# A GNN and FFN block: the last four weight splits wait for low parts, and checks of weights move behind low parts

## The chip, the cores and the metric

The kernel runs on one core of a Trainium2 chip. The metric is the device time of one execution in microseconds. Before the change it is 387.78 us, the median of three runs (387.66 to 388.58).

## The reference, cut to what matters

The block takes 384 nodes with 1024 features. It normalises them, runs a graph attention with 16 heads over 12288 typed edges, adds the result to the input, normalises again, and runs a gated FFN whose weights are ternary (-1, 0, 1) with a scale for each output. The change lies in the FFN alone:

```python
def _L0_ffn_ref(x, w1_w, w1_s, w2_w, w2_s, h1_w, h1_s, h2_w, h2_s, w3_w, w3_s):
    h = silu(tlin(x, w1_w, w1_s)) * tlin(x, w2_w, w2_s)      # 1024 -> 512, gate
    h = gelu(tlin(h, h1_w, h1_s), approximate=False)         # 512 -> 512
    h = gelu(tlin(h, h2_w, h2_s), approximate=False)         # 512 -> 512
    return tlin(h, w3_w, w3_s)                               # 512 -> 1024, added to x
```

with tlin(x, w, s) = (x @ w.T) * s, all in float32.

## The kernel before

Each float32 operand of a matmul is split in two numbers of a narrower type: a high part, which ScalarE writes as a rounded copy, and a low part, which is the operand less its high part. A product is the sum of up to three passes: high by high, high by low and low by high.

Weights come in units of 128 x 1024 through two rings of four buffers each (`stage`, `w_hi`, `w_lo`, and the same names with `_b`); `ffn_ring(u)` tells which ring a unit uses. The FFN has 16 units, numbered from `U_F1` = 56: eight for the gate (w1 and w2 in turn), two for h1 (64, 65), two for h2 (66, 67), and four for w3 (68 to 71, `U_W3` = 68). ScalarE writes their high parts (L659, counted by `ffn_hi`). VectorE writes the first three units' low parts, and GpSimd the other thirteen (L494, counted by `ffn_lo`), one after another as their high parts come.

As the FFN's weights are ternary, their low parts are usually zero, and the kernel finds out at run time whether they are. For each unit, VectorE's `check` (L1088) reduces the low part to its largest magnitude, one per partition, in a column of `inexact`. For each pair of units, numbered q, TensorE's `sum_lows(q)` (L1383) adds these up over the partitions, VectorE's `flag(q)` (L1094) turns the sum into an integer, and TensorE's `where_inexact(q, ...)` reads that integer into a register and runs the passes with the weights' low part only where it isn't zero. `sum_lows(q)` waits until 2q+2 checks are done. SP's loads of later units into the rings also wait for checks: the loads of the last four wait for checks 5 to 8.

The activations of the hidden layers are 12 tiles of 128 x 384, numbered n: 0 to 3 come from the gate, 4 to 7 from the first GELU layer, 8 to 11 from the second. For each, ScalarE writes the high part (`hidden_hi`, L679), and VectorE the low part (`hidden_lo`, L1129, counted by `f_lo`): a subtraction whose two inputs and whose output are all in SBUF. TensorE's products for the next layer wait for the low parts tile by tile (L1425, through `ready`); ScalarE's GELU of tile n waits for `f_lo` to reach n-1, since `ffn_g` has two buffers (L697). TensorE runs three of the four inner steps of a layer's first two tiles ahead of their last steps, so the last step waits for the newest low part.

The output layer (`out_part`, L1460) makes two halves of 512 columns from three node tiles each. The first half uses w3 units 0 and 1, the second units 2 and 3. VectorE multiplies each result by the scale (L1152) and adds the input (L1155); SP stores it.

All order on an engine is written by hand: each engine has its own program and runs it in that order, and semaphores tie the engines together. Before the change, VectorE's program around the FFN reads, with `check` numbers as units:

```python
            for j in range(4):
                check(U_F1 + RING + 2 * j)
                flag(j + 1)
                ...                          # ffn_h, tile j of the gate (L1136)
                check(U_F1 + RING + 2 * j + 1)
                hidden_lo(j)
            for n in range(4, 12):
                if n < 8:
                    check(U_W3 + n - 4)
                if n in (7, 11):
                    flag(5 + (n - 7) // 4)
                hidden_lo(n)
            flag(7)
```

Of the kernel before, what the change touches and what calls it, by code (L numbers as in the profile page):

```python
# [60 lines left out]
U_IV, U_Q, U_AT, U_WO, U_F1, U_H1, U_W3, UNITS = 8, 16, 32, 48, 56, 64, 68, 72  # L61
# [11 lines left out]
def gnn_ffn(nc, x_in, edge_turns, edge_types, etw, weights, cols, bo, w3_s, table, out):  # L73

    table_nat = table[0:TABLES * CELLS].rearrange("(t s p m) one -> p t s (m one)", t=TABLES, p=P, m=NODES)
    with ExitStack() as ctx:
        def sem(name):
            return ctx.enter_context(nc.semaphore(name))
# [206 lines left out]
        f_lo = sem("f_lo")  # L285
# [10 lines left out]
        def f32(ap):  # L296
            return ap.bitcast(F32)
# [4 lines left out]
        def flag_cell(q):  # L302

            b = 6 if q == 0 else 4 if q < FFN_UNITS // 2 - 1 else 0
            return bank[b][0:1, q:q + 1]

        def ffn_ring(u):

            return ((stage_b, w_hi_b, w_lo_b), (stage, w_hi, w_lo))[(u - U_F1) // RING % 2]

        def ffn_act(n):

            return (f_in_hi[:, n], f_in_lo[:, n]) if n < 8 else (w3_in_hi[:, n - 8], w3_in_lo[:, n - 8])
# [83 lines left out]
        def _(pool):  # L397
# [93 lines left out]
            for u in range(U_F1 + DVE_LOWS, UNITS):  # L491
                st, hi, lo = ffn_ring(u)
                pool.wait_ge(ffn_hi, u - U_F1 + 1)
                pool.tensor_tensor(lo[:, u % RING], st[:, u % RING], f32(hi[:, u % RING]), ALU.subtract).then_inc(ffn_lo, 1)  # L494


# [206 lines left out]
        def _(dve):  # L703
# [377 lines left out]
            def check(u):  # L1081

                n = u - U_F1
                if n < DVE_LOWS:
                    dve.wait_ge(ffn_own, n + 1)
                else:
                    dve.wait_ge(ffn_lo, n - DVE_LOWS + 1)
                nc.vector.tensor_reduce(inexact[:, n:n + 1], f32(ffn_ring(u)[2][:, n % RING]), AX.X, ALU.max,  # L1088
                                        apply_absolute_value=True).then_inc(checked, 1)

            def flag(q):

                dve.wait_ge(summed, q + 1)
                nc.vector.tensor_scalar(flags[0:1, q:q + 1], flag_cell(q), 0.0, None, ALU.is_gt).then_inc(flag_ready, 1)  # L1094
# [30 lines left out]
            def hidden_lo(n):  # L1125
                src = ffn_h if n < 4 else ffn_g
                dve.wait_ge(f_hi, n + 1)
                hi, lo = ffn_act(n)
                nc.vector.tensor_tensor(lo, src[:, n % 2], f32(hi), ALU.subtract).then_inc(f_lo, 1)  # L1129
# [4 lines that stand above are left out]
                dve.wait_ge(f_act, j + 1)  # L1134
                dve.wait_ge(unit_used, U_F1 + 2 * j + 2 + 1)
                nc.vector.scalar_tensor_tensor(out=ffn_h[:, j % 2], in0=bank[2 * (j % 2) + 1][:, 0:NODES],  # L1136
                                               scalar=col[:, C_S2 + j:C_S2 + j + 1], in1=ffn_g[:, j % 2],
                                               op0=ALU.mult, op1=ALU.mult).then_inc(f_mul, 1)
                check(U_F1 + RING + 2 * j + 1)
                hidden_lo(j)  # L1140
            for n in range(4, 12):
                if n < 8:
                    check(U_W3 + n - 4)
                if n in (7, 11):
                    flag(5 + (n - 7) // 4)
                hidden_lo(n)
            flag(7)
            dve.wait_ge(w3s_in, 16)
            for n in range(2 * NT):
                h, s = n // NT, n % NT  # L1150
                dve.wait_ge(tok_done, 8 + n + 1)
                nc.vector.tensor_tensor(yt[:, n], bank[5 - 3 * h + s][:], rowvec[:, h * HALF:(h + 1) * HALF],  # L1152
                                        ALU.mult).then_inc(y_mul, 1)
                dve.wait_ge(y_mul, n + 1)
                nc.vector.tensor_tensor(yt[:, n], yt[:, n], xs[:, s, h * HALF:(h + 1) * HALF], ALU.add).then_inc(y_ready, 1)  # L1155

# [2 lines left out]
        def _(pe):  # L1159
# [219 lines left out]
            def sum_lows(q):  # L1379

                pe.wait_ge(checked, 2 * q + 2)
                for n in range(2):
                    last = nc.tensor.matmul(flag_cell(q), inexact[:, 2 * q + n:2 * q + n + 1], ones[:], start=n == 0,  # L1383
                                            stop=n == 1, skip_group_check=True)
                last.then_inc(summed, 1)

            def where_inexact(q, products):

                pe.wait_ge(flag_ready, q + 1)
                count = pe.value_load(flags[0:1, q:q + 1])  # L1390
                with pe.If(count != 0):
                    products()
# [13 lines left out]
            def ffn_tile(u, offset, kt, acts, a0, dst, parts, ready, sums=()):  # L1406

                _, hi, lo = ffn_ring(u)

                def columns(k):  # L1410
                    return slice(offset + k * P, offset + (k + 1) * P)

                def low():
                    for k in range(kt):
                        nc.tensor.matmul(dst[:, 0:NODES], lo[:, u % RING, columns(k)], acts[0][:, a0 + k],
                                         start=False, stop=False)

                for k in parts:
                    pe.wait_ge(ready[0], ready[1] + k)
                    for m in range(2):  # L1420
                        if k == kt - 1 and m == 1:
                            for q in sums:
                                sum_lows(q)
                            where_inexact((u - U_F1) // 2, low)
                        last = nc.tensor.matmul(dst[:, 0:NODES], hi[:, u % RING, columns(k)], acts[m][:, a0 + k],  # L1425
                                                start=k == 0 and m == 0, stop=k == kt - 1 and m == 1)
                return last

            for j in range(4):
                for n in range(2):  # L1430
                    u = U_F1 + 2 * j + n
# [23 lines left out]
            def out_part(h, s, pair, k2, m):  # L1455

                u = U_W3 + 2 * h + pair
                _, hi, lo = ffn_ring(u)
                a, w = ((w3_in_hi, hi), (w3_in_lo, hi), (w3_in_hi, lo))[m]
                return nc.tensor.matmul(bank[5 - 3 * h + s][:], a[:, 2 * pair + k2, s * P:(s + 1) * P],  # L1460
                                        w[:, u % RING, k2 * HALF:(k2 + 1) * HALF],
                                        start=pair == k2 == m == 0, stop=pair == k2 == m == 1)

            def out_low(h):
                def products():
                    for s in range(NT):
                        for pair in range(2):
                            for k2 in range(2):
                                out_part(h, s, pair, k2, 2)
                return products  # L1470
# [5 lines left out]
                    for m in range(2):  # L1476
                        out_part(0, s, 0, k2, m)
            pe.wait_ge(f_lo, 12)
            sum_lows(7)
            where_inexact(6, out_low(0))  # L1480
            for s in range(NT):
                for k2 in range(2):
                    for m in range(2):
                        last = out_part(0, s, 1, k2, m)
                last.then_inc(tok_done, 1)

            pe.wait_ge(ffn_hi, FFN_UNITS)
            for s in range(NT):
# [80 lines left out]
```

## Time and profile before

| | |
|---|---|
| median of three runs | 387.78 us |
| the profiled execution's own time | 387.5 us |
| its span (first to last instruction) | 385.7 us |
| mean granted TensorE clock | 0.980 of full speed |
| TensorE matmul busy | 360.6 us (93%) |
| VectorE busy | 303.2 us (79%) |
| ScalarE busy | 210.1 us (54%) |
| GpSimd busy | 194.9 us (51%) |

An engine's busy time is the sum over its instructions; the engines work beside each other, so the shares don't add up to the span. A timeline's row is one instruction, or several of a kind in a row ("x4"), with its start, its duration, engine, line, output and inputs, and in brackets how long the engine was idle before it and what ended that. The chain of waits goes back from the last instruction to what released it, step by step, and is shown in order of time. The granted clock is given as a share of 2.4 GHz.

### The profile page before, as it was taken

What the parts mean: (1) busy time and instruction counts of PE and PEld (TensorE: products, weight loads), DVE (VectorE), ACT (ScalarE), POOL (GpSimd) and SP (SyncE); (2) the same over time, 40 slices, a digit from 0 to 9 for tenths busy, and PEclk for the clock granted to TensorE, in tenths of its full rate; (3) what the DMA queues carried; (4) which work ended last, traced back from release to release, by engine and by line L of the source; (5) the groups of instructions that cost most, each with busy time, mean ns of one, the idle gap of its engine ahead of it and who ended that gap; (6) DMA issues with size and microseconds to landing.
All of it is one profiled execution on the core that took longest, in us unless ns stands there. A gap on an engine that the chain in (4) does not pass through costs nothing.

```text
span 385.7 us, 6191 instructions
## 1 busy us (share of the span) xinstructions
PE 360.6 (93%) x1970; PEld 332.2 (86%) x1970; DVE 303.2 (79%) x831; ACT 210.1 (54%) x372; POOL 194.9 (51%) x174
## 2 busy tenths in 40 slices
PE   5799999999999999988699999999898998999795
PEld 5699988889999999987698898898886886898674
DVE  3998789878988995689687697886976788777736
ACT  2873443333424424434787788788875743864540
POOL 8736777777777676403244333432350100999300
PEclk9699999999999999999899999999999999899999
DMA  6956345433333333783931341333327352250004
GB/s 237 405 200 164 122 153 173 157 109 111 109 110 111 109 116 117 244 248 42 269 100 56 116 126 60 95 96 110 97 66 314 112 174 98 93 181 2 2 2 163
DMA packets 19277, 51.78 MB, mean 134 GB/s; under 512 B 5104, under 2 KB 6736, under 8 KB 19248
## 3 DMA queue, kind: packets, MB, share of 16 engines
q1 hardware_dynamic: 14832, 46.98, 36.6%
q0 software_dynamic: 3984, 3.98, 4.9%
q10 hardware_dynamic: 432, 0.44, 0.3%
q8 instruction: 17, 0.28, 0.3%
q14 instruction: 12, 0.10, 0.1%
HBM read 44.27 MB, written 3.98 MB: 125 GB/s over the span
## 4 chain that ended last, share of the span: by engine, by line
PE 64%; DVE 17%; ACT 7%; issue 7%; DMA 3%; DVEq 1%; ACTq 0%
PE bank L1191 27%; PE bank L1205 14%; PE bank L1425 8%; PE bank L1311 4%; DVE prob L983 3%; PE bank L1460 3%; DMA k_lo<-k_lo 2%; PE bank L1301 2%; ACT prob L602 2%; DVE k_lo L963 2%; PE bank L1288 2%; PE bank L1258 2%; ACT w_hi L505 2%; ACT q L596 2%; DVE stats L718 2%
## 5 line engine op out<-in xcount | busy, mean ns | idle before, releaser
L458 POOL DMA_INDIRECT table<-evalue,cell x90 | 98.6, 1095 | 38.6 <-issue 22.9
L505 ACT ACTIVATE w_hi<-stage 128x1024 fp32r<-128x1024 f32 x56 | 59.0, 1056 | 18.9 <-PE bank L1205 17.8
L475 POOL TENSOR_TENSOR w_lo<-stage,w_hi 128x1024 fp32r<-128x1024 f32 x14 | 33.6, 2398 | 62.5 <-ACT w_hi L505 62.5
L1191 PE MATMUL bank<-xt_hi,w_hi 128*128 128x384 f32 x184 | 61.6, 335 | 0.0
L1191 PE MATMUL bank<-xt_lo,w_hi 128*128 128x384 f32 x184 | 61.5, 334 | 0.0
L1191 PE MATMUL bank<-xt_hi,w_lo 128*128 128x384 f32 x184 | 61.5, 334 | 0.0
L709 DVE TENSOR_TENSOR w_lo<-stage,w_hi 128x1024 fp32r<-128x1024 f32 x39 | 46.6, 1196 | 6.0 <-ACT w_hi L505 6.0
L549 ACT ACTIVATE qk_hi<-bank,col 128x384 fp32r<-128x384 f32 x24 | 14.0, 582 | 62.9 <-PE bank L1191 62.9
L1191 PE MATMUL bank<-qk_hi,w_lo 128*128 128x384 f32 x128 | 43.5, 340 | 0.0
L1191 PE MATMUL bank<-qk_hi,w_hi 128*128 128x384 f32 x128 | 43.4, 339 | 0.0
L1191 PE MATMUL bank<-qk_lo,w_hi 128*128 128x384 f32 x128 | 42.9, 335 | 0.0
L999 DVE TENSOR_TENSOR pt_lo<-bank,pt_hi 128x384 fp32r<-128x384 f32 x48 | 24.4, 549 | 21.2 <-ACT pt_hi L608 21.2
L602 ACT ACTIVATE prob<-prob,negmax 128x384 f32<-128x384 f32 x48 | 29.2, 611 | 17.0 <-DVE negmax L983 16.8
L1191 PEld LDWEIGHTS bank<-xt_hi,w_hi 128*128 128x128 f32 x184 | 34.5, 188 | 0.1
L1191 PEld LDWEIGHTS bank<-xt_lo,w_hi 128*128 128x128 f32 x184 | 34.5, 188 | 0.0
L1191 PEld LDWEIGHTS bank<-xt_hi,w_lo 128*128 128x128 f32 x184 | 34.5, 188 | 0.0
L821 DVE SCALAR_TENSOR_TENSOR junk<-rows,codes,later 128x128 bf16<-128x128 f32 x90 | 26.8, 349 | 0.0
L878 DVE SCALAR_TENSOR_TENSOR qk_lo<-bank,col,qk_hi 128x384 fp32r<-128x384 f32 x24 | 14.8, 616 | 14.1 <-ACT qk_hi L549 14.1
L494 POOL TENSOR_TENSOR w_lo_b<-stage_b,w_hi_b 128x1024 fp32r<-128x1024 f32 x5 | 12.5, 2524 | 26.3 <-DVE xn L754 26.3
L983 DVE CUSTOM_DVE_ANT_0 prob<-bank,mask 128x384 f32<-128x384 f32 x48 | 24.6, 546 | 0.5 <-PE bank L1288 0.3
L1311 PE MATMUL bank<-pt_hi,v 128*128 128x384 f32 x48 | 19.4, 404 | 6.0 <-DVE pt_lo L999 6.0
L1191 PEld LDWEIGHTS bank<-qk_hi,w_hi 128*128 128x128 f32 x128 | 24.1, 188 | 0.0
(166 smaller groups left out, 899.4 us busy)
## 6 DMA issues: line engine op xcount, KB each, us to landing
stage<-in_weights SPq DMA_DIRECT2D x64, 512.0 KB, 3.3
stage_b<-in_weights SPq DMA_DIRECT2D x8, 512.0 KB, 5.1
table<-zeros SPq DMA_DIRECT2D x4, 576.0 KB, 12.0
over<-table POOLq DMA_DIRECT2D x6, 384.0 KB, 6.5
xs<-in_x SPq DMA_DIRECT2D x3, 512.0 KB, 5.6
k_hi<-k_hi SPq DMA_DIRECT2D x8, 192.0 KB, 4.5
k_lo<-k_lo SPq DMA_DIRECT2D x8, 192.0 KB, 4.9
xs<-in_bo POOLq DMA_DIRECT2D x3, 512.0 KB, 11.0
```

The source lines that it names most:

```text
L458: pool.indirect_dma_start(out=table, out_offset=bass.IndirectOffsetOnAxis(ap=cell[:, t:t + 1], axis=0), in_=evalue[:, t:t + 1], in_offset= ...
L475: pool.tensor_tensor(w_lo[:, slot], stage[:, slot], f32(w_hi[:, slot]), ALU.subtract).then_inc(lo_ready, 1)
L505: nc.scalar.activation(w_hi[:, slot], stage[:, slot], ACT.Copy).then_inc(hi_ready, 1)
L602: nc.scalar.activation(prob[:, hh, s], prob[:, hh, s], ACT.Exp, scale=-1.0, bias=negmax[:, hh, s:s + 1], accum_out=psums[:, hh, s:s + 1]). ...
L709: nc.vector.tensor_tensor(w_lo[:, slot], stage[:, slot], f32(w_hi[:, slot]), ALU.subtract).then_inc(lo_ready, 1)
L821: nc.vector.scalar_tensor_tensor(out=out_d, in0=rows[:, p % 2, TURNS * d:TURNS * to], scalar=codes[:, TURNS * t:TURNS * t + 1], in1=later[ ...
L983: nc.vector.tensor_tensor_reduce(prob[:, hh, s], bank[2 + s][:, 0:NODES], mask8[:, s], -SCALE, 3e38, ALU.add, ALU.min, negmax[:, hh, s:s + ...
L999: nc.vector.tensor_tensor(pt_lo[:, m], bank[PROB_BANKS[hh][m]][:, 0:NODES], f32(pt_hi[:, m]), ALU.subtract).then_inc(pt_l, 1)
L1191: last = nc.tensor.matmul(dst[:, 0:NODES], wp[:, slot, w], ap[:, a0 + k], start=n == 0, stop=n == last_n)
L1205: last = nc.tensor.matmul(dst[:], ap[:, a0 + k, a], wp[:, slot, c], start=k == 0 and m == 0, stop=k == 2 * pairs - 1 and m == 2)
L1311: last = nc.tensor.matmul(bank[7][:, 0:NODES], v2[:, m, h], pt[:, m], start=m == 0 and n == 0, stop=m == NT - 1 and n == 1)
L1425: last = nc.tensor.matmul(dst[:, 0:NODES], hi[:, u % RING, columns(k)], acts[m][:, a0 + k], start=k == 0 and m == 0, stop=k == kt - 1 and ...
```

## The change

GpSimd waits, ahead of the split of the first w3 unit, until the low parts of tiles 0 to 3 are done. On VectorE, the low part of tile 3 goes ahead of the check of unit 11 of the FFN (h2's second). The four checks of w3 units, which stood ahead of the low parts of tiles 4 to 7, move: two stand behind the low part of tile 7, two behind that of tile 11. Flag 7 moves behind the second output multiply, and on TensorE its sum moves behind the second node tile of the first half.

```diff
             for u in range(U_F1 + DVE_LOWS, UNITS):
                 st, hi, lo = ffn_ring(u)
                 pool.wait_ge(ffn_hi, u - U_F1 + 1)
+                if u == U_W3:
+                    pool.wait_ge(f_lo, 4)
                 pool.tensor_tensor(lo[:, u % RING], st[:, u % RING], f32(hi[:, u % RING]), ALU.subtract).then_inc(ffn_lo, 1)
...
+                if j == 3:
+                    hidden_lo(j)
                 check(U_F1 + RING + 2 * j + 1)
-                hidden_lo(j)
+                if j < 3:
+                    hidden_lo(j)
             for n in range(4, 12):
-                if n < 8:
-                    check(U_W3 + n - 4)
                 if n in (7, 11):
                     flag(5 + (n - 7) // 4)
                 hidden_lo(n)
-            flag(7)
+                if n == 7:
+                    check(U_W3)
+                    check(U_W3 + 1)
+            check(U_W3 + 2)
+            check(U_W3 + 3)
             dve.wait_ge(w3s_in, 16)
             for n in range(2 * NT):
                 h, s = n // NT, n % NT
                 dve.wait_ge(tok_done, 8 + n + 1)
                 nc.vector.tensor_tensor(yt[:, n], bank[5 - 3 * h + s][:], rowvec[:, h * HALF:(h + 1) * HALF],
                                         ALU.mult).then_inc(y_mul, 1)
+                if n == 1:
+                    flag(7)
                 dve.wait_ge(y_mul, n + 1)
...
             pe.wait_ge(f_lo, 12)
-            sum_lows(7)
             where_inexact(6, out_low(0))
             for s in range(NT):
                 for k2 in range(2):
                     for m in range(2):
                         last = out_part(0, s, 1, k2, m)
                 last.then_inc(tok_done, 1)
+                if s == 1:
+                    sum_lows(7)
```

## Rows read from the trace of the kernel before

**Rows 1.** Chain of waits, 330 to 386 us: start us, us, what.

```profile
336.36 5.75 PE bank L1425 x32
...
356.34 1.15 DVE f_in_lo L1129
...
357.63 0.41 PE bank L1425
...
360.48 1.13 DVE inexact L1088
...
363.21 0.48 DVE f_in_lo L1129
...
363.73 1.66 PE bank L1425 x8
...
370.46 2.74 PE bank L1460 x12
...
373.37 8.40 PE bank L1460 x36
```

**Rows 2.** Timeline of VectorE, 325 to 386 us: start us, us, instruction.

```profile
344.43 0.65 DVE L1129 TENSOR_TENSOR f_in_lo<-ffn_h,f_in_hi 128x384 fp32r<-128x384 f32 x1
...
350.33 2.11 DVE L1129 TENSOR_TENSOR f_in_lo<-ffn_h,f_in_hi 128x384 fp32r<-128x384 f32 x1
...
356.25 1.23 DVE L1129 TENSOR_TENSOR f_in_lo<-ffn_h,f_in_hi 128x384 fp32r<-128x384 f32 x1
...
359.92 0.56 DVE L1129 TENSOR_TENSOR f_in_lo<-ffn_g,f_in_hi 128x384 fp32r<-128x384 f32 x1 [1.31 <-ACT f_in_hi L679]
...
364.78 0.53 DVE L1129 TENSOR_TENSOR f_in_lo<-ffn_g,f_in_hi 128x384 fp32r<-128x384 f32 x1
367.76 0.56 DVE L1129 TENSOR_TENSOR w_in_lo<-ffn_g,w_in_hi 128x384 fp32r<-128x384 f32 x1 [2.44 <-ACT w_in_hi L679]
...
371.67 0.56 DVE L1129 TENSOR_TENSOR w_in_lo<-ffn_g,w_in_hi 128x384 fp32r<-128x384 f32 x1 [1.15 <-ACT w_in_hi L679]
...
374.61 0.69 DVE L1152 TENSOR_TENSOR yt<-bank,rowvec 128x512 f32<-128x512 f32 x1 [1.05 <-PE bank L1460]
```

**Rows 3.** Timeline of GpSimd, 349 to 360 us, the last four splits.

```profile
349.64 2.39 POOL L494 TENSOR_TENSOR w_lo<-stage,w_hi 128x1024 fp32r<-128x1024 f32 x1
352.00 2.71 POOL L494 TENSOR_TENSOR w_lo<-stage,w_hi 128x1024 fp32r<-128x1024 f32 x1
354.67 2.40 POOL L494 TENSOR_TENSOR w_lo<-stage,w_hi 128x1024 fp32r<-128x1024 f32 x1
357.01 2.70 POOL L494 TENSOR_TENSOR w_lo<-stage,w_hi 128x1024 fp32r<-128x1024 f32 x1
```

**Rows 4.** Timeline of ScalarE, 355 to 359 us, around the first GELU.

```profile
355.25 0.53 ACT L679 ACTIVATE f_in_hi<-ffn_h 128x384 fp32r<-128x384 f32 x1 [2.33 <-DVE ffn_h L1136]
...
356.74 1.28 ACT L697 ACT_TABLE_LOAD   x1
358.75 0.58 ACT L697 ACTIVATE ffn_g<-bank,col 128x384 f32<-128x384 f32 x1 [0.73 <-PE bank L1425]
```

**Rows 5.** Timeline of TensorE, 330 to 377 us.

```profile
330.67 0.53 PE L1425 MATMUL bank<-xt_hi,w_hi_b 128*128 128x384 f32 x1
330.99 0.53 PE L1425 MATMUL bank<-xt_lo,w_hi_b 128*128 128x384 f32 x1
...
358.27 0.44 PE L1425 MATMUL bank<-f_in_lo,w_hi_b 128*128 128x384 f32 x1 [0.23 <-issue]
...
376.84 0.39 PE L1460 MATMUL bank<-w_hi,w_in_lo 128*128 128x512 f32 x1
```

**Rows 6.** Busy time of the engines by stretch, PEclk the granted clock, 326 to 333 us.

```profile
326.00:328.00 2.00, 0.85 (x8) 0.62 (x7) 1.60 (x6) 0.30 (x1) 0.18 (x1) 1.00 0.00 0
...
329.00:329.50 0.50, 0.50 (x3) 0.40 (x4) 0.50 (x2) 0.50 (x2) 0.50 (x1) 0.91 0.00 0
...
332.50:333.00 0.50, 0.50 (x3) 0.50 (x3) 0.50 (x1) 0.48 (x2) 0.50 (x2) 0.68 0.00 0
```

## The prediction

> **What bounds the kernel now.** I read the chain of waits over the last 60 us first, then the timelines of VectorE, GpSimd, ScalarE and TensorE over the same stretch, then the granted clock. The chain [rows 1] shows where the end is made. Through the gate projections it is TensorE alone (32 matmuls in 5.75 us, 0.18 each). Behind them it hops: the low part of tile 3 ends at 357.49, TensorE picks it up at 357.63, the first GELU comes at 358.75 [rows 4], and checks of weights, 1.13 us each, stand on the chain between low parts, as at 360.48. The low part of tile 6 ends at 363.69 and releases TensorE at 363.73. In the output layer TensorE is dense to 381.77; a multiply, an add and the last store follow. So the change acts on a stretch that is on the path, from 355 to 367 us, and what it gains or loses there goes to the end one to one.
>
> Two things set this stretch. The first is the order on VectorE: a low part behind a check comes 1.13 us late. The second is on VectorE's timeline [rows 2]: the same operation, a 128x384 subtract with both operands in SBUF, takes 0.56 us at 359.92 but 2.11 and 1.23 us at 350.33 and 356.25. GpSimd's timeline [rows 3] explains it: the 128x1024 splits then running end at 349.64+2.39 = 352.03 and 354.67+2.40 = 357.07, and those low parts end at 352.44 and 357.48, 0.41 us after. A low part that meets a split waits for that split's end, and the next split records 2.71 instead of 2.40 us. After 359.71 GpSimd has nothing left, and every later low part takes about 0.55.
>
> **The change, part by part.** Times are on the profiled execution's axis (387.5 us, its span 385.7); the median of the timed runs, 387.78, is 0.28 above it, which I add at the end.
>
> *Low part 3 goes ahead of the check, and GpSimd is idle for it.* ScalarE writes its high part from 355.25 for 0.53 us [rows 4], so it starts at 355.80 and, at 0.56, ends at 356.36 instead of 357.49: 1.13 us sooner. TensorE could finish tile 4 at 357.6. But the GELU's table load, 356.74 to 358.02 [rows 4], is late next, so the first GELU moves only from 358.75 to 358.04: 0.71 us gained. Low part 4, at 359.92 before, is now wanted at 359.21.
>
> *The added wait.* Queued behind it on GpSimd are the four w3 splits; VectorE's four w3 checks wait for them, and nothing else does. They leave 349.64 to 359.71 and start when low part 3 is done: 356.46 with a pickup of 0.1 us (TensorE's was 0.14). Starts lie 2.36 us apart undisturbed (349.64 to 352.00) and 2.67 with a low part in between (352.00 to 354.67). Split 1 runs to 358.86; split 2, from 358.82, to 361.22. Low part 4 arrives at 359.21, inside split 2, and ends at 361.22+0.41 = 361.6 (360.48 before). Split 3, from 361.18 with 2.71, ends at 363.9; low part 5 goes behind it, 364.3. Split 4 ends at 366.5, low part 6 at 366.95 (363.69 before), and low part 7, with a flag between, at 367.5 (365.3 before). The splits used to collide with two low parts, one of them hidden under dense matmuls; now they meet four that TensorE stands waiting for. The bounds: none of the four waits (rival 3), or all wait as above; the two rows that met a split in its middle are nearest, so I take the waits.
>
> The one step that no row shows is who goes first when a split and a second low part both wait. I take the alternation just used. If low part 5 follows low part 4 directly, low part 6 ends near 364.8, but split 4 then comes in under the flag and low part 7 still ends near 367.5, so the end hardly differs.
>
> The Trainium skill's page "SBUF — State Buffer", section "Who interferes with whom", says that a VectorE instruction with two SBUF inputs and a GpSimd instruction that reads SBUF exclude each other, and that the one issued first keeps the shared port for its whole length. Rows 2 and 3 agree as far as they go (the 2.11 us at 350.33). By that rule split 3, waiting since 361.2, would go ahead of low part 5, which is the emptier stretch for TensorE; taken as certain, it would move some 0.1 of chance from rival 1 to the forecast, whose 391.6 would stay.
>
> *What TensorE makes of it.* Released at 367.0 instead of 363.73 (+3.27), it has 28 matmuls to the output layer. At full clock these are 28 x 0.18, with the flag sum's 0.17 (373.20 to 373.37) and 0.3 for the last one's tail: 5.5 us. Before it took 6.73 (363.73 to 370.46 [rows 1]), because it waited again for low part 7 and for flags to be read (357.63 [rows 1] to 358.27 [rows 5] is such a read: 0.64 where 0.18 is normal). These waits now lie behind queued matmuls. The output layer starts 3.27-1.23 = 2.04 us later, at 372.5.
>
> *The clock.* From 361.5 to 367.0 TensorE would have four matmuls. In the trace of before it had a thin stretch of transposes (0.85 of 2 us busy from 326 to 328); the granted clock fell from 2.4 to 1.2 GHz at about 329.4, although matmuls were running again, and was back by about 332.8 [rows 6]. In the low stretch matmuls stand 0.32 us apart (330.67 to 330.99 [rows 5]) against 0.18. The new stretch is longer and emptier than the one that cost the clock, so I expect the fall: 3.4 us of dense work at 0.32 instead of 0.18 lose 3.4 x (1 - 0.18/0.32) = 1.5 us. Bounds: 0 (it holds) and 1.9 (4.3 us of dense work fall into it). I take 1.5.
>
> *The checks that moved.* Those of w3 units 0 and 1 now stand behind low part 7, 367.5 to 369.8. Low part 8 came 4.0 us after TensorE's release (363.73 to 367.76 [rows 2]); some 0.8 of that are waits that drop out, so it is wanted at 370.2 and the checks cost nothing, with 0.4 us of cover. Checks 2 and 3 stand behind low part 11 with 2.26 us; before, 2.4 us lay between its end (372.23) and the first output multiply (374.61 [rows 2]), which can now come 0.17 us sooner. Cost 0 to 0.1. SP's weight loads hang on checks up to the eighth, all ahead of what moved.
>
> *Flag 7 and its sum.* The sum leaves the spot ahead of the second pair (0.17 us) and stands behind the second node tile: nothing on balance. The flag stands behind the second output multiply, three operations of 0.69 from 374.61: 376.65, less that 0.17. TensorE wants to go on at 376.84 [rows 5] and needs 0.14 to see the flag and 0.46 to read it: 377.1, and the flag's own time. Cost 0.3, between 0 (the read hides) and 0.6.
>
> **Sum.** +2.0 (low parts behind the splits, the 0.71 gained already in it) + 1.5 (clock) + 0.3 (flag 7) = +3.8: 391.3 for an execution like the profiled one, 391.6 as a median.
>
> **The rivals.**
> 1. *Blocked, but the clock holds.* +2.0+0.3 = +2.3: 390.1. For it: the four matmuls break the gap, and if low part 5 follows low part 4 directly, eight more run near 365 to 366. Against: [rows 6].
> 2. *Low parts win every contest they can*: 4 and 5 pass together (362.1), 6 and 7 together ahead of split 4. Then low part 7 ends at 365.4, as before, and only flag 7 is left: +0.3, 388.1, no change. For it: a low part does get in between two splits [rows 2, 3]. Against: the flag between 6 and 7 lets split 4 in.
> 3. *Faster: the splits don't hold up low parts 4 to 7.* Then the GELUs run at ScalarE's pace from 358.04, low part 6 ends at 361.9, and the output layer starts at 362.0+5.5 = 367.5, 3.0 us sooner; with flag 7 it is -2.7: 385.1. It decides at low part 4: if that ends by 359.8 while split 2 runs, this is the case. For it: the low part at 344.43 took only 0.65 us [rows 2]. Against: that one came where one split ended (the two others came into the middle of one and waited it out).
> 4. *The change doesn't do what it says*: the new wait is already met when the splits come up. Excluded by times: split 1 could go at 349.64, and low part 3 ends at 356.36.
>
> **How the numbers follow.** Forecast (blocked, clock falls) 0.48; rival 1, 0.25; rival 2, 0.12; rival 3, 0.15; rival 4 none. A difference under 0.3% (1.2 us) can't be told from none here. So slower 0.73, the same 0.12, faster 0.15. The range leaves out rival 3 and little else: from 387.6 (rival 2 with flag 7 nearly free) to 392.4 (clock loss 1.9, flag 0.6, checks 0.1). The forecast's own range is 390.8 to 392.4.
>
> **What would show it.** In the changed kernel's timelines: low parts 2 and 3 at 0.56 us; the table load right ahead of the first GELU; GpSimd's last four splits from low part 3's end for some 10 us, with low parts 4, 5 and 6 each ending 0.4 us behind a split; a granted clock of 0.50 for about 3 us around low part 7; a TensorE gap ahead of the second matmul of the output's second half. Low part 4 at 0.56 us would prove the forecast wrong at its root; a clock of 1.00 throughout takes 1.5 us off it.

## The result, and the profile after

The changed kernel takes 393.03 us (median of 4 runs, 391.26 to 394.06), the kernel before on the same chip 387.82 (387.66 to 388.58): a ratio of 1.012, 95% interval 1.0097 to 1.0143 (the two medians alone give 1.013). It is slower, as forecast, but by about 1.4 us more than forecast, and 0.6 us above the top of the range. The profiled execution took 393.5 us, with a span of 391.7.

VectorE's timeline after, which answers to [rows 2] (start us, duration us, instruction; in brackets the idle time ahead of it and what ended that):

```profile
356.57 0.56 DVE L1131 TENSOR_TENSOR f_in_lo<-ffn_h,f_in_hi 128x384 fp32r<-128x384 f32 x1 [0.59 <-ACT f_in_hi L681]
...
359.97 2.45 DVE L1131 TENSOR_TENSOR f_in_lo<-ffn_g,f_in_hi 128x384 fp32r<-128x384 f32 x1 [1.71 <-ACT f_in_hi L681]
362.34 2.70 DVE L1131 TENSOR_TENSOR f_in_lo<-ffn_g,f_in_hi 128x384 fp32r<-128x384 f32 x1
364.97 2.70 DVE L1131 TENSOR_TENSOR f_in_lo<-ffn_g,f_in_hi 128x384 fp32r<-128x384 f32 x1
...
367.66 0.54 DVE L1131 TENSOR_TENSOR f_in_lo<-ffn_g,f_in_hi 128x384 fp32r<-128x384 f32 x1
368.13 2.33 DVE L1090 TENSOR_REDUCE inexact<-w_lo 128x1 f32<-128x1024 f32 x2
372.50 0.56 DVE L1131 TENSOR_TENSOR w_in_lo<-ffn_g,w_in_hi 128x384 fp32r<-128x384 f32 x1 [2.05 <-ACT w_in_hi L681]
...
381.55 0.14 DVE L1096 TENSOR_SCALAR flags<-bank 1x1 int32<-1x1 f32 x1
```

The low part of tile 3 is down from 1.23 to 0.56 us. The three behind it, which took about 0.55 us before, take 2.45, 2.70 and 2.70. GpSimd's timeline gives the cause; it answers to [rows 3] (the four splits together, then, from narrower windows, the second and third, and the fourth):

```profile
357.27 9.98 POOL L496 TENSOR_TENSOR w_lo<-stage,w_hi 128x1024 fp32r<-128x1024 f32 x4 [6.62 <-DVE f_in_lo L1131]
...
359.62 5.02 POOL L496 TENSOR_TENSOR w_lo<-stage,w_hi 128x1024 fp32r<-128x1024 f32 x2
...
364.59 2.67 POOL L496 TENSOR_TENSOR w_lo<-stage,w_hi 128x1024 fp32r<-128x1024 f32 x1
```

The four splits start when low part 3 lets them and run until 367.25, over exactly the stretch in which low parts 4, 5 and 6 are wanted. The third split ends at 364.64 and low part 5 at 365.04; the fourth ends at 367.26 and low part 6 at 367.67: each low part ends 0.4 us behind a split. ScalarE, answering to [rows 4], has its table load directly ahead of the first GELU:

```profile
357.51 1.28 ACT L699 ACT_TABLE_LOAD   x1
358.80 0.58 ACT L699 ACTIVATE ffn_g<-bank,col 128x384 f32<-128x384 f32 x1
```

The chain of waits, answering to [rows 1] (start us, us, what), now runs through VectorE for 7.71 us where before it took TensorE, checks and low parts in turn:

```profile
359.97 7.71 DVE f_in_lo L1131 x3
...
367.73 7.42 PE bank L1434 x27
...
375.69 4.57 PE bank L1469 x20
...
382.25 0.46 issue
382.71 5.07 PE bank L1469 x21
```

Two things stand here that cost more than I had forecast. The 27 pieces of TensorE work behind the release take 7.42 us. And 0.46 us of issue stands inside the output layer, which had no such piece before. The windows explain the first (us, then busy time of PE, PEld, DVE, ACT and POOL, the granted clock, DMA), answering to [rows 6]:

```profile
363.00:364.00 1.00, 0.16 (x1) 0.00 (x0) 1.00 (x1) 0.62 (x2) 1.00 (x1) 1.00 0.00 0
364.00:365.00 1.00, 0.00 (x0) 0.00 (x0) 1.00 (x2) 0.00 (x0) 1.00 (x2) 1.00 0.00 0
365.00:366.00 1.00, 0.62 (x2) 0.30 (x2) 1.00 (x2) 0.83 (x2) 1.00 (x1) 1.00 0.00 0
366.00:367.00 1.00, 0.00 (x0) 0.00 (x0) 1.00 (x1) 0.28 (x1) 1.00 (x1) 0.65 0.00 0
...
369.00:370.00 1.00, 1.00 (x5) 1.00 (x4) 1.00 (x2) 0.00 (x0) 0.00 (x0) 0.50 0.00 0
...
373.00:374.00 1.00, 1.00 (x7) 1.00 (x7) 0.53 (x2) 0.53 (x2) 0.00 (x0) 0.93 0.00 0
```

TensorE does almost nothing from 363 to 367.7. The granted clock falls from 2.4 to 1.2 GHz in the 367th microsecond (0.65 there is a mean of full and half), stays at 0.50 although TensorE is dense from 367.73, and is back in the 374th. TensorE's timeline shows the second (answering to [rows 5]):

```profile
367.73 0.69 PE L1434 MATMUL bank<-f_in_hi,w_hi_b 128*128 128x384 f32 x1 [2.01 <-DVE f_in_lo L1131]
...
375.52 0.39 PE L1469 MATMUL bank<-w_hi,w_in_hi 128*128 128x512 f32 x1
...
381.39 0.86 PE L1469 MATMUL bank<-w_hi,w_in_hi 128*128 128x512 f32 x3
382.71 0.51 PE L1469 MATMUL bank<-w_hi,w_in_lo 128*128 128x512 f32 x1 [0.46 <-issue]
```

Three matmuls stand 0.23 us apart from 381.39, so the next is due at 382.07; it starts at 382.71, 0.64 late, behind the read of flag 7, which VectorE finished writing at 381.69.

### Four terms

To compare traces I count from one event that nothing in the change can move: the start of VectorE's multiply for gate tile 3 (354.60 before, 355.36 after). The columns are us from there, but the third, which is the output layer's first matmul start to its last; the total ends with the last add on VectorE.

| profiled execution | low part 7 ends | output layer starts | output layer | total |
|---|---|---|---|---|
| before | 10.71 | 15.70 | 11.08 | 28.62 |
| changed | 12.84 | 20.16 | 11.86 | 33.86 |
| e1_no_wait | 11.34 | 16.35 | 11.83 | 30.03 |
| e2_wait_only | 14.39 | 20.46 | 11.08 | 33.38 |
| e3_fill | 12.91 | 17.93 | 11.82 | 31.59 |
| e4_changed_again | 12.83 | 19.67 | 11.85 | 33.36 |
| e5_flag_early | 12.81 | 20.26 | 11.59 | 33.69 |
| e6_no_wait_flag_early | 10.04 | 15.03 | 11.58 | 28.45 |
| e7_held_clock | 10.10 | 15.11 | 11.61 | 28.57 |
| e8_memset | 8.71 | 13.71 | 11.83 | 27.38 |
| e9_spread | 8.72 | 13.72 | 11.08 | 26.64 |
| e10_spread_no_wait | 9.99 | 14.99 | 11.09 | 27.92 |

In the eight traces in which the granted clock was 1.00 from low part 7 on, the output layer starts 4.99 to 5.02 us after low part 7's end. In the changed kernel's two traces and e5's it takes 7.32, 6.84 (e4) and 7.45 us (e5): 2.3, 1.8 and 2.4 more, behind a clock of 1.2 GHz.

The spans differ by 391.7 - 385.7 = 6.0 us. Of this 0.76 lies ahead of the event (354.60 to 355.36), where the change does not act; most of it arises from 185 to 195 us, where the granted clock of these two executions differs:

```profile
185.00:190.00 5.00, 3.41 (x16) 3.35 (x16) 1.66 (x4) 2.57 (x7) 2.36 (x1) 0.66 1.08 265
```

is the kernel before, and the next two windows are the changed one:

```profile
185.00:190.00 5.00, 3.49 (x13) 3.43 (x14) 1.58 (x4) 2.58 (x6) 2.36 (x1) 0.54 1.09 236
190.00:195.00 5.00, 5.00 (x26) 5.00 (x25) 4.24 (x12) 3.78 (x7) 0.55 (x1) 0.78 0.59 171
```

Over the 12 traces of this study the event falls anywhere from 354.07 to 357.62, so this part is variation and no effect of the change. The other 5.24 us (33.86 - 28.62) are the change's: 2.23 for the later start of the output layer at full clock (17.93 in e3_fill, below, against 15.70), 2.23 for the clock (20.16 - 17.93), and 0.78 in the output layer (11.86 - 11.08).

### The profile page after: what moved, and what is told of

The parts are those of the page before. It is cut to its first block, busy times and chain, and to the rows that moved or that the text cites. A ratio compares the mean times of both kernels' runs of the same rounds, so it can differ in the third digit from the quotient of the medians.

```text
span 391.7 us, 6192 instructions
## 1 busy us (share of the span) xinstructions
PE 363.4 (93%) x1970; PEld 333.4 (85%) x1970; DVE 307.7 (79%) x831; ACT 210.3 (54%) x372; POOL 194.8 (50%) x174
## 4 chain that ended last, share of the span: by engine, by line
PE 65%; DVE 15%; ACT 7%; issue 6%; DMA 4%; DVEq 1%; SPq 0%; ACTq 0%
PE bank L1200 27%; PE bank L1214 14%; PE bank L1434 8%; PE bank L1320 4%; DVE prob L985 3%; PE bank L1469 3%; DMA stage<-in_weights 2%; PE bank L1297 2%; DMA k_lo<-k_lo 2%; PE bank L1310 2%; DVE f_in_lo L1131 2%; DVE k_lo L965 2%; PE bank L1267 2%; ACT w_hi L507 2%; ACT prob L604 2%
## 5 line engine op out<-in xcount | busy, mean ns | idle before, releaser
L1200 PEld LDWEIGHTS bank<-qk_hi,w_lo 128*128 128x128 f32 x128 | 24.3, 190 | 0.0
```

The costliest lines, as they stand in the source:

```text
L1200: last = nc.tensor.matmul(dst[:, 0:NODES], wp[:, slot, w], ap[:, a0 + k], start=n == 0, stop=n == last_n)
```

## The experiments

My theory after the result: the wait puts the splits onto three low parts that TensorE stands waiting for (A); TensorE's empty stretch then costs the clock; and the read of flag 7, which comes too soon after the flag is written, holds TensorE up. Two rivals: the moved checks and flags make the loss, not the wait (B); or a busy GpSimd holds VectorE up whatever it does, so that its reading of SBUF is not the point (C).

The ratios are to the kernel before, timed beside each group of runs on the same chip: 388.34 us beside e1 to e4 (17 runs), 387.89 beside e5 to e8 (29 runs), 388.08 beside e9 and e10 (17 runs).

### e1_no_wait: the change without its wait

```diff
-                if u == U_W3:
-                    pool.wait_ge(f_lo, 4)
```

> The changed kernel without GpSimd's wait; VectorE's and TensorE's moved steps stay. Theory A (the wait costs, by moving four splits onto low parts 4 to 7, and TensorE's clock falls in the gap): splits run again for 10 us from about 350 to 360, low part 3 meets one and ends no sooner than before, low parts 4 to 7 take 0.56 us each; the output layer starts about 1 us sooner than in the kernel before, the clock stays at 1.00 there, and flag 7's late place costs 0.7: 387.5 us, between 386.9 and 388.2. Theory B (the moved checks, sum and flag cost, not the wait): 392 to 393, as the changed kernel.

Measured: 388.52 us (10 runs, 387.58 to 391.01), ratio 1.0004 (0.9982 to 1.0026). What is left of the change makes no difference that can be measured, so the wait is what makes the changed kernel slow. VectorE's timeline, first and second low part of the stretch:

```profile
356.47 1.66 DVE L1129 TENSOR_TENSOR f_in_lo<-ffn_h,f_in_hi 128x384 fp32r<-128x384 f32 x1 [0.59 <-ACT f_in_hi L679]
...
360.57 0.56 DVE L1129 TENSOR_TENSOR f_in_lo<-ffn_g,f_in_hi 128x384 fp32r<-128x384 f32 x1 [1.31 <-ACT f_in_hi L679]
```

Low part 3 meets a split again, in its middle, and takes 1.66 us; the later ones take 0.56. So the move ahead of the check is worth its 1.13 us only if GpSimd is idle then. The time came out 0.3 us above the range on record. The late flag was in that range (0.7 expected, 11.83 - 11.08 = 0.75 measured); the clock was not: expected to hold, it fell in this profile:

```profile
357.00:358.00 1.00, 0.24 (x2) 0.00 (x0) 1.00 (x1) 0.98 (x2) 1.00 (x2) 1.00 0.00 0
358.00:359.00 1.00, 0.50 (x2) 0.27 (x2) 1.00 (x2) 0.69 (x1) 1.00 (x1) 1.00 0.00 0
359.00:360.00 1.00, 0.85 (x4) 0.53 (x5) 0.26 (x1) 0.58 (x1) 1.00 (x1) 1.00 0.00 0
...
361.00:362.00 1.00, 1.00 (x5) 1.00 (x4) 0.53 (x2) 0.53 (x2) 0.00 (x0) 0.50 0.08 16
```

TensorE was thin from 357 to 360, with 1.03 us idle ahead of the matmul that waits for low part 3, and the clock was at 1.2 GHz by 361. Such a stretch does not always cost the clock: in e10 (below) the same three microseconds were thinner still, busy for 0.14, 0.41 and 0.83, and it stayed at 1.00:

```profile
358.00:359.00 1.00, 0.41 (x1) 0.19 (x1) 1.00 (x2) 0.59 (x1) 0.00 (x0) 1.00 0.00 0
```

### e2_wait_only: the kernel before, with only the wait added

```diff
                 pool.wait_ge(ffn_hi, u - U_F1 + 1)
+                if u == U_W3:
+                    pool.wait_ge(f_lo, 4)
```

> The kernel before with GpSimd's wait alone; checks, flag 7 and its sum stay where they were. Theory A: checks of w3 units, which stand ahead of low parts 4 to 7, now also wait for the late splits, and low parts behind them collide with the next split: low part 7 ends about 3.5 us later than before, the clock falls for 3 to 7 us, output layer 5 to 6 us later: 393.5 us, 392 to 395. Theory B: within 1 us of 387.8.

Measured: 392.68 us (4 runs, 391.62 to 393.88), ratio 1.0103 (1.0062 to 1.0144), inside the range. With e1, rival B falls: the wait alone costs as much as the whole change, the moves alone nothing that can be measured. Here the checks stand between the low parts, and VectorE waits for the splits in them:

```profile
360.43 1.22 DVE L1090 TENSOR_REDUCE inexact<-w_lo 128x1 f32<-128x1024 f32 x1 [2.54 <-POOL w_lo L496]
361.57 1.59 DVE L1131 TENSOR_TENSOR f_in_lo<-ffn_g,f_in_hi 128x384 fp32r<-128x384 f32 x1
```

2.54 us idle for the split, a check of 1.22, then a low part that meets the next split. That makes low part 7 1.55 us later than in the changed kernel (14.39 against 12.84), so moving the checks away does help once the wait is there. Its output layer takes 11.08 us: flag 7 is where it was before.

### e3_fill and e4_changed_again: TensorE kept at work in the hole

```diff
                 for k in parts:
+                    if u == U_H1 + 2 and offset == 0 and k in (1, 2):
+                        for _ in range(8 + k):
+                            nc.tensor.matmul(bank[5][:, 0:NODES], w_hi_b[:, 0, 0:P],
+                                             f_in_hi[:, 0], start=True, stop=True)
                     pe.wait_ge(ready[0], ready[1] + k)
```

e3 is the changed kernel with these 19 matmuls into a bank that nothing reads; e4 is the changed kernel itself, once more, on the same chip.

> The changed kernel with 9 and 10 idle matmuls (results not used) put on TensorE where it waits for low parts 5 and 6. Theory A: low parts as in the changed kernel (2.4 to 2.7 us each), granted clock 1.00 from there to the last matmul, the 28 matmuls ahead of the output layer back at 0.17 to 0.18 us, so 2.3 to 2.5 us less than the changed kernel: 390.5, 390.0 to 391.0, with less spread between runs. Rival (the clock falls for another reason than this gap, or its fall doesn't set the end): 392 to 393.5.

> The changed kernel again, beside the others on the same chip. If the length of the low-clock stretch differs from execution to execution, times spread over 391 to 394 us and go down as the mean granted clock goes up; median 392.8. If the spread was that of the first day: within 0.5 us of each other.

Measured: e3 391.27 us (8 runs, 390.12 to 391.9), ratio 1.0066 (1.0049 to 1.0084); e4 393.02 (4 runs, 392.98 to 394.76), ratio 1.0131 (1.0093 to 1.017). TensorE's timeline and a window of e3:

```profile
366.24 1.91 PE L1430 MATMUL bank<-f_in_hi,w_hi_b 128*128 128x384 f32 x10
...
368.46 0.45 PE L1437 MATMUL bank<-f_in_hi,w_hi_b 128*128 128x384 f32 x1 [0.31 <-DVE f_in_lo L1131]
```

```profile
367.00:370.00 3.00, 2.69 (x16) 2.37 (x15) 3.00 (x5) 0.00 (x0) 0.99 (x1) 1.00 0.00 0
```

The clock holds, low part 7 ends where it does in the changed kernel (12.91 and 12.84), and the output layer starts 2.23 us sooner than in the first profile of the changed kernel and 1.74 sooner than in e4's. The medians differ by 1.75 us. So the clock's part is shown by its removal, and it is 1.7 to 2.2 us. e3's time lies 0.3 us above the range on record: the gain was put at 2.3 to 2.5 and came out smaller, because I took it from one profile: in e4 the clock fell about a microsecond earlier against the release than in the first trace, and so less of its low stretch lay in dense work. Two expectations failed. e4's times do not go down as the mean clock goes up: 392.98 us came at the lowest mean clock (0.969), 394.76 at 0.972. And e3's runs spread as widely as e4's, over 1.8 us each.

### e5_flag_early: flag 7 ahead of the output multiplies

```diff
             check(U_W3 + 3)
+            flag(7)
             dve.wait_ge(w3s_in, 16)
 ...
-                if n == 1:
-                    flag(7)
 ...
-                if s == 1:
+                if s == 0:
                     sum_lows(7)
```

> The changed kernel, but flag 7's sum stands behind the first node tile and flag 7 ahead of the first output multiply. If flag 7's place costs what the trace of the changed kernel shows (11.9 us from the first to the last matmul of the output layer where it was 11.1), that stretch goes back to 11.1 to 11.5 (up to 0.4 of it a wait for the last two checks), and TensorE's gap ahead of the second matmul of the second half is gone. If the 0.8 us come from the moved checks alone, the stretch stays at 11.9. The low parts and the clock's fall as in the changed kernel.

Measured: one run, 395.51 us, too few for a verdict. Its event lies at 357.62, 2.3 us later than in the first trace of the changed kernel and ahead of anything changed, so the total says nothing; the output layer does: 11.59 us instead of 11.86, just above the 11.5 on record. The gap ahead of the second half's matmul is gone, and another has come, in TensorE's timeline:

```profile
382.12 0.24 PE L1391 MATMUL bank<-ones,inexact 128*1 128x1 f32 x4 [0.41 <-DVE inexact L1090]
```

The flag's sum now waits 0.41 us for the last of the four checks. So the early flag needs the checks out of its way, which e9 gives it.

### e6_no_wait_flag_early: e1 and e5 together

> Without GpSimd's wait and with flag 7 early. Theory A: the checks' move alone is worth about 1.0 us ahead of the output layer, and the flag costs nothing or 0.4: 387.2 us, 386.6 to 387.8, a little faster than the kernel before or the same, with a spread of 1 to 3 us from the clock. Theory B (the checks' move gives nothing): 387.8 to 388.5.

Measured: 387.81 us (12 runs, 385.88 to 389.17), ratio 0.9993 (0.9975 to 1.001). No difference that can be measured, and the time lies where the ranges of the two theories meet (387.8), so it does not decide between them. In the trace, with the clock at 1.00 there, the output layer starts 0.67 us sooner than before (15.03 against 15.70) and takes 0.50 longer (11.58, as in e5): what the moved checks gain, the flag's wait takes back.

### e7_held_clock: e6 with TensorE filled at two thin places

```diff
+                    if n == 1 and s == 1:
+                        pe.wait_ge(ffn_hi, 1)
+                        for _ in range(12):
+                            nc.tensor.matmul(bank[5][:, NODES:HALF], w_hi_b[:, 0, 0:P],
+                                             w_hi_b[:, 0, 0:P], start=True, stop=True)
 ...
+                    if u == U_H1 and offset == 0 and k == 3:
+                        for _ in range(6):
+                            nc.tensor.matmul(bank[5][:, 0:NODES], w_hi_b[:, 0, 0:P],
+                                             f_in_hi[:, 0], start=True, stop=True)
```

> The run without wait and with flag 7 early, plus idle matmuls (results not used): 12 small ones between the last two node tiles of the second normalisation's transposes, 6 ahead of the wait for low part 3. If thin stretches of TensorE take the clock, its low stretches at the gate projections and in the hidden layers are gone or rarer, which is worth 0 to 1.5 us each: 386.2 us, 385.5 to 387.2, and less spread than without. If not, as the run without them, 387.2.

Measured: 388.01 us (12 runs, 386.98 to 389.5), ratio 1.0003 (0.9989 to 1.0017). The expected gain (386.2) did not come. It decides little: the trace of e6, without the filling, already had no low stretch behind 200 us, so there was nothing in it to win.

### e8_memset: the same GpSimd time, but nothing read

```diff
-                pool.tensor_tensor(lo[:, u % RING], st[:, u % RING], f32(hi[:, u % RING]), ALU.subtract).then_inc(ffn_lo, 1)
+                if u < U_W3:
+                    pool.tensor_tensor(lo[:, u % RING], ...).then_inc(ffn_lo, 1)
+                else:
+                    pool.memset(yt[:, u - U_W3], 0.0)
+                    pool.memset(f32(lo[:, u % RING]), 0.0).then_inc(ffn_lo, 1)
```

It leaves the low parts of w3's weights out.

> The changed kernel with the four late splits replaced, each by two memsets of 512 and 1024 columns, which read no SBUF (left out: the low parts of w3; zeros are written). They run from low part 3's end for about 6 us and so beside low parts 4 to 6. If a split holds a low part up because both read SBUF through one port, low parts 4 to 7 take 0.56 us beside the memsets, the output layer starts 2.5 to 3 us sooner than in the kernel before, less 0.8 for flag 7: 386, 385.3 to 387.5. If any GpSimd work on SBUF holds it up, low parts 4 to 6 take 0.8 to 1.5 us and the time is 388 to 390.

Measured: 386.79 us (10 runs, 385.94 to 387.56), ratio 0.9961 (0.9946 to 0.9977). GpSimd's timeline, and VectorE's beside it:

```profile
360.20 0.53 POOL L499 MEMSET yt<- 128x512 f32 x1
360.67 0.96 POOL L500 MEMSET w_lo<- 128x1024 f32 x1
```

```profile
360.20 0.56 DVE L1135 TENSOR_TENSOR f_in_lo<-ffn_g,f_in_hi 128x384 fp32r<-128x384 f32 x1 [1.71 <-ACT f_in_hi L685]
361.23 0.56 DVE L1135 TENSOR_TENSOR f_in_lo<-ffn_g,f_in_hi 128x384 fp32r<-128x384 f32 x1 [0.48 <-ACT f_in_hi L685]
```

GpSimd is busy without a break from 357.48 to 363.0, and the low parts take 0.56 us all the same. C falls: a busy GpSimd that writes SBUF does not hold them up. What the memsets leave out is the splits' reading of SBUF. That agrees with the Trainium skill's page "SBUF — State Buffer", section "Who interferes with whom": a VectorE instruction with two SBUF inputs contends with a GpSimd instruction that reads SBUF, not with one that only writes it. The memsets last 5.5 us, not the splits' 9.98, but low parts 4 to 6 all fall beside them; without the contention low part 7 ends 12.84 - 8.71 = 4.1 us sooner. The output layer starts 1.99 us sooner than in the kernel before (13.71 against 15.70), not the 2.5 to 3 on record, because the chain there no longer hangs on low parts: from 358.15 to 369.46 it is TensorE's own work, but for 0.53 us of issue.

### e9_spread and e10_spread_no_wait: a version made of what held

```diff
-            for u in range(U_F1 + DVE_LOWS, UNITS):
+            for u in range(U_F1 + DVE_LOWS, UNITS - 1):
 ...
-                if u == U_W3:
+                if u == U_W3 + 2:
                     pool.wait_ge(f_lo, 4)
 ...
+            check(U_W3)
             for n in range(4, 12):
 ...
                 if n == 7:
-                    check(U_W3)
                     check(U_W3 + 1)
-            check(U_W3 + 2)
+                    check(U_W3 + 2)
+                if n == 10:
+                    ffn_split_lo(U_W3 + 3)
             check(U_W3 + 3)
+            flag(7)
 ...
```

e9 takes e5's kernel. GpSimd does two of the four splits at once, the third behind low part 3, and VectorE the fourth in a free stretch behind low part 10. One check goes ahead of low part 4. e10 is e9 without the wait.

> A version made of what held: low part 3 ahead of the check, but GpSimd's wait stands ahead of the third w3 split alone (it runs from low part 3's end and is over before low part 4), VectorE makes the fourth w3 split itself between low parts 10 and 11, the checks stand in VectorE's idle stretches (one ahead of low part 4, two behind low part 7, one behind low part 11), flag 7 ahead of the first output multiply. Theory A: low parts 3 to 7 all take 0.56 us, the output layer starts 2.5 to 3 us sooner than in the kernel before and keeps its 11.1 us: 385.4, 384.9 to 386.4. If low part 4 still meets the third split (it would have to start 0.35 us late): 387 to 388.

> The same without any wait on GpSimd: its third w3 split runs when its high part comes, so low part 3 meets it and ends 1.1 to 1.3 us later than in the run with the wait, the GELU follows TensorE instead of the table load, 0.7 us later; everything behind as in that run. Theory A (a wait is worth as much as the meeting that it moves away): 0.5 to 0.9 us over that run, 386.1, 385.6 to 387.2. If meetings did not matter there: the same time as that run.

Measured: e9 385.85 us (6 runs, 384.9 to 387.27), ratio 0.9947 (0.9927 to 0.9967); e10 387.08 (12 runs, 386.38 to 388.79), ratio 0.9973 (0.9959 to 0.9988). Both beat the kernel before, e9 by 0.5%. VectorE's timeline of e9, and GpSimd's third split:

```profile
355.29 0.56 DVE L1131 TENSOR_TENSOR f_in_lo<-ffn_h,f_in_hi 128x384 fp32r<-128x384 f32 x1 [0.59 <-ACT f_in_hi L681]
...
358.69 0.56 DVE L1131 TENSOR_TENSOR f_in_lo<-ffn_g,f_in_hi 128x384 fp32r<-128x384 f32 x1 [0.59 <-ACT f_in_hi L681]
...
367.88 1.22 DVE L1080 TENSOR_TENSOR w_lo<-stage,w_hi 128x1024 fp32r<-128x1024 f32 x1
...
371.83 0.15 DVE L1096 TENSOR_SCALAR flags<-bank 1x1 int32<-1x1 f32 x1 [0.98 <-PE bank L1393]
```

```profile
355.99 2.38 POOL L496 TENSOR_TENSOR w_lo<-stage,w_hi 128x1024 fp32r<-128x1024 f32 x1 [1.84 <-DVE f_in_lo L1131]
```

One split fits between low parts 3 and 4 (355.99 + 2.38 = 358.37, and low part 4 comes at 358.69), four do not. The fourth costs VectorE 1.22 us in a place where it had time, and flag 7, ahead of the output multiplies and not held up by checks, brings the output layer back to 11.08 us. In e10 low part 3 meets the third split, and the GELU then comes late behind TensorE:

```profile
356.37 1.86 DVE L1129 TENSOR_TENSOR f_in_lo<-ffn_h,f_in_hi 128x384 fp32r<-128x384 f32 x1 [0.59 <-ACT f_in_hi L679]
```

```profile
359.51 0.58 ACT L697 ACTIVATE ffn_g<-bank,col 128x384 f32<-128x384 f32 x1 [0.92 <-PE bank L1433]
```

1.86 - 0.56 = 1.3 us, which is the totals' difference (27.92 - 26.64) and close to that of the medians (1.2). Both are more than was on record (0.5 to 0.9): the GELU comes 0.9 us later, not 0.7. In e9 the output layer starts 1.98 us sooner than before, where 2.5 to 3 were expected; the time lies inside its range. So the wait is worth having for one split, and ruins the stretch for four.

## Why the prediction was wrong

*Mechanism.* The likeliest case came: blocked, and the clock falls. Low part 3 took 0.56 us; the table load became the limit ahead of the GELU, as the 0.71 us of gain assumed; the splits ran for 9.98 us ("some 10 us"). The splits met three low parts, not the four named; by the working's own times the last split ends ahead of low part 7. The alternation that no row had shown came, and TensorE was released at 367.73; the forecast's 367.0 on its own axis, moved by the 0.76 that lies ahead of the change, is 367.76. Split 3 waited behind low part 4, low part 5 behind split 3, and so on, each holding until the other was through: that is also the rule of the Trainium skill's "SBUF — State Buffer", section "Who interferes with whom" (the one issued first keeps the shared port for its whole instruction), and the 2.45, 2.70 and 2.70 us agree.

*What TensorE makes of it*, +2.04: measured 2.23 with the clock held (e3). 0.2 off, most of it a reading: I took 370.46, from the chain, as the output layer's start, where its first matmul starts at 370.30 in TensorE's timeline.

*The clock*, 1.5 with 1.9 at most: this is the step that failed, and with it the price of flag 7 below. It measured 2.23 in the first trace and 1.74 in e4's. I took the 3.4 us of the low stretch in [rows 6] for the length of any low stretch. In the changed kernel it lasted from about 366.3 to 373.1, and 5.3 us of dense work (367.73 to 373.0) fell into it, by the working's own formula 5.3 x (1 - 0.18/0.32) = 2.3. The upper bound of 1.9 allowed for 4.3 us of dense work at half clock; e4 stays inside it, the first trace does not. It rested on the same single stretch, and so was no bound. The trace of the kernel before had shown a longer one, with 5.6 us of TensorE's work in it, which I did not use (windows as in [rows 6]; the clock is low from 12.0 to 18.8):

```profile
12.00:13.00 1.00, 0.00 (x0) 0.00 (x0) 0.86 (x6) 0.96 (x3) 0.84 (x4) 0.50 1.03 409
13.00:14.00 1.00, 0.79 (x4) 0.80 (x5) 0.93 (x3) 1.00 (x3) 1.00 (x3) 0.50 1.05 415
14.00:18.00 4.00, 4.00 (x18) 3.85 (x17) 3.96 (x10) 3.38 (x8) 3.56 (x5) 0.50 1.05 397
18.00:19.00 1.00, 1.00 (x5) 1.00 (x5) 1.00 (x3) 0.98 (x3) 0.00 (x0) 0.60 1.07 401
```

In the 12 traces every low stretch that was over before the output layer's end lasted 3.4 or 6.8 us: 3.4 in [rows 6] and in e1 (360.7 to 364.1), 6.8 near low part 7 in the first trace, e2, e4 (365.2 to 372.0) and e5. In [rows 6] and e1 TensorE's dense work was already running when the clock fell; in the other four over 1 us of idle time still lay ahead of it. What sets the length is open, as no run varied that alone.

*Flag 7*, 0.3 with 0.6 at most: measured 0.78, and 0.74 to 0.77 in e1, e3, e4 and e8, so it lies outside its bounds in every trace that has the flag there. I forecast 0.14 us until TensorE sees the flag and 0.46 for its read, from [rows 5]. From the flag's end at 381.69 to the next matmul's start at 382.71 there is 1.02 us, where I had 0.60. That makes this matmul 0.64 late, and 0.12 more comes with its own length (0.51 instead of 0.39). The place of the flag is shown to be the cause: with the flag where it was (e2) or ahead of the multiplies with no check in its way (e9, e10) the stretch is 11.08 or 11.09.

*The checks that moved.* The two behind low part 7 cost nothing, as forecast: they are done at 370.46, and low part 8 comes at 372.50. The two behind low part 11 end at 379.7 and hold up the first output multiply by some 0.1 to 0.2 us (forecast 0 to 0.1); that is not on the path by itself, but it pushes flag 7.

*Sum and range.* By terms 2.23 + 2.23 + 0.78 = 5.24 us instead of 3.84, and 387.8 + 5.24 = 393.0 is the median measured. That these agree to 0.1 us is partly luck: e4's trace gives 33.36 - 28.62 = 4.74, and the medians beside it 393.02 - 388.34 = 4.68. There the clock is 0.2 over its forecast and flag 7 is 0.5 over. The top of the range added the three upper bounds, 0.4 + 0.3 + 0.1, and two of these were drawn from one row each. Nor did the range allow for the spread of the runs: 2.8 us here (391.26 to 394.06), and 386.85 to 389.54 for the kernel before in the 29 runs beside e5 to e8, where the runs shown ahead of the prediction spread over 0.9.

*The rivals.* The case in which the clock holds was put at 390.1 and is priced by e3 at 391.27; what it lacked is 0.5 for flag 7, the 0.2 above, and 0.5 by which the kernel before is slower beside e3 (388.34). The case in which low parts win every contest did not occur in any trace. The faster one, splits that don't hold up the low parts, was put at 385.1; e8 has that mechanism at 386.79. The rival had the output layer start 3.0 us sooner and flag 7 cost 0.3; in e8 it starts 1.99 sooner and the flag costs 0.75.

## What to carry to other kernels

A wait that takes a GpSimd split off one VectorE subtract moves it onto the next ones. Before you add it, lay the split's whole duration over the new stretch and count every two-input operation that it will meet; the version that wins lets in just as many as fit between two of them (here one), and gives the rest to an engine with free time. When an edit opens a hole in TensorE's work, price the dense work behind it at half clock over the longest low stretch that the old trace shows anywhere (here 6.8 us, not 3.4), and let the range run to all of it. A flag that TensorE reads belongs well ahead of the read: here the next matmul came 1.02 us after the flag, while flag 7 written 2.4 us (e9, 371.98 to 374.34) or 3.3 us (the kernel before) ahead of that matmul cost nothing.

## What the runs showed of the hardware that I had not expected

- Splits on GpSimd and subtracts on VectorE took turns: three low parts in a row recorded 2.45, 2.70 and 2.70 us instead of 0.56, and no two of them ran between two splits.
- A split of 128x1024 costs GpSimd 2.38 us and VectorE 1.22 (both in e9).
- The clock fell in e1 behind three microseconds with TensorE busy for 0.24, 0.50 and 0.85, and held in e10 through 0.14, 0.41 and 0.83; in the changed kernel it stayed at 1.2 GHz for over 5 us of dense work.
- From the end of flag 7's writing on VectorE to the start of the matmul behind its read 1.02 us passed on TensorE in the changed kernel.
